# Scattering a graph network's edge-node rows while the node stage runs, with the node stage's own rows sent by indirect transfers

**Trace summary.** How to read it: one execution, slowest core, us unless ns; L and a number is a source line. 1 busy time by engine, 2 the same in 40 slices (tenths; PEclk the granted TensorE clock), 3 DMA queues, 4 the chain that set the end, 5 groups by cost and what they waited for, 6 DMA issues and landing times.

```text
span 8310.2 us, 71239 instructions
## 1 busy us (share of the span) xinstructions
PE 5591.7 (67%) x21165; PEld 2554.3 (31%) x21165; DVE 4685.0 (56%) x6907; ACT 2486.9 (30%) x4074; POOL 3329.1 (40%) x3604
## 2 busy tenths in 40 slices
PE   2997985434578455676767676666666799999940
PEld 1433443122233212222222222223445444444410
DVE  5563332133456566786868686873576466666640
ACT  1563332111133111111111111113321366666630
POOL 3777754565545332434434343436207100000026
PEclk9997887655568677888878788887788899999975
DMA  2003556897877677887879797974103000000000
GB/s 79 11 9 114 210 208 108 74 74 79 106 152 153 187 247 218 247 259 205 262 203 263 204 262 215 260 241 39 23 17 13 14 12 16 13 14 15 11 18 19
DMA packets 556165, 1012.61 MB, mean 122 GB/s; under 512 B 100880, under 2 KB 294692, under 8 KB 555398
## 3 DMA queue, kind: packets, MB, share of 16 engines
q1 hardware_dynamic: 449094, 949.91, 32.2%
q0 software_dynamic: 106688, 58.16, 18.9%
HBM read 804.42 MB, written 203.67 MB: 121 GB/s over the span
## 4 chain that ended last, share of the span: by engine, by line
PE 36%; DMA 19%; POOL 13%; issue 13%; DVE 12%; ACT 4%; SPq 1%; POOLq 0%; DVEq 0%; ACTq 0%
POOL gathered L844 7%; DMA gathered<-table,idx_slot 6%; PE ps L979 5%; DMA blocks<-net 5%; PE ps L1367 5%; DMA ring<-net 5%; PE ps L1041 4%; POOL pair_slot L844 2%; DVE ring L2169 2%; PE ps L1129 2%; PE ps L1130 2%; DMA table<-w 2%; POOL out_dram L963 2%; POOL last_of L859 2%; PE ps L1134 1%
## 5 line engine op out<-in xcount | busy, mean ns | idle before, releaser
L844 POOL DMA_INDIRECT gathered<-table,idx_slot x2156 | 2099.6, 974 | 1571.6 <-DVE ring L2169 896.3
L2169 DVE TENSOR_TENSOR ring<-ring,ps 128x1024 f32<-128x1024 f32 (+2 forms) x1008 | 1073.4, 1082 | 476.9 <-DMA ring<-net 434.2
L1041 PE MATMUL ps<-ring,mats 128*32 128x512 f32 (+2 forms) x4032 | 721.1, 663 | 382.7 <-DVE ring L2169 319.6
L979 PE MATMUL ps<-mats,gathered 128*128 128x128 f32 x1029 | 220.9, 359 | 819.3 <-DMA gathered<-table,idx_slot 778.5
L979 PE MATMUL ps<-mats,w 128*128 128x128 f32 x1324 | 304.9, 378 | 578.5 <-DVE w L2680 249.7
L958 POOL COPY idx_slot<-idx_run_end 128x16 int32<-128x16 int32 (+2 forms) x14 | 2.7, 196 | 1549.2 <-SPq L826 1531.4
L837 POOL COPY idx_slot<-idx_row 128x16 int32<-128x16 int32 (+2 forms) x154 | 33.3, 216 | 1134.9 <-SPq L559 1039.5
L979 PEld LDWEIGHTS ps<-mats,gathered 128*128 128x128 f32 x1029 | 149.1, 179 | 984.4 <-DMA gathered<-table,idx_slot 887.6
L2236 DVE SCALAR_TENSOR_TENSOR x_block<-ps,bias,blocks 128x512 f32<-128x512 f32 x300 | 224.6, 749 | 379.5 <-PE ps L1134 379.3
L1041 PEld LDWEIGHTS ps<-ring,mats 128*32 128x32 f32 x4032 | 157.0, 126 | 890.0 <-issue 548.3
L979 PEld LDWEIGHTS ps<-mats,w 128*128 128x128 f32 x1324 | 206.7, 190 | 677.8 <-issue 300.0
(11 more groups left out here) (294 smaller groups left out, 11911.1 us busy)
## 6 DMA issues: line engine op xcount, KB each, us to landing
ring<-net SPq DMA_DIRECT2D x792, 512.0 KB, 9.6
blocks<-net SPq DMA_DIRECT2D x264, 512.0 KB
net<-ring SPq DMA_DIRECT2D x176, 512.0 KB, 2.8
table<-w SPq DMA_DIRECT2D x165, 256.0 KB, 2.9
gathered<-table,idx_slot POOLq DMA_INDIRECT x2352, 4.7
ring<-net SPq DMA_DIRECT2D x144, 256.0 KB, 4.7
ring<-d_sp SPq DMA_DIRECT2D x122, 256.0 KB, 7.5
x_sp<-x_block SPq DMA_DIRECT2D x79, 256.0 KB, 8.3
```

The lines of the kernel that those rows point to most:

```text
L844: pool.indirect_dma_start(dests(k), None, rows, bass.IndirectOffsetOnAxis(ap=dst[:, k:k + 1], axis=0)).then_inc(done, 16)
L979: last = nc.tensor.transpose(dst[:, k * P:k * P + P], src[:, k * P:k * P + P], mat["ident"])
L1041: last = mm(message[t * D:t * D + D, 0:wd(i)], adders[2 * m + c], ring[slot][:, c * wd(i):(c + 1) * wd(i)], start=(m == 0 and c == 0), sto ...
L2169: v.tensor_tensor(pair, pair, state, ALU.mult).then_inc(sig["pr"][S_], 1)
```

**Starting point.**

- median of 3 runs: 8308.76 us (8304.67 to 8310.48)
- the profiled execution: 8311.99 us, span 8310.2 us
- PE busy: 5591.7 us, 67% of the span
- DVE busy: 4685.0 us, 56%
- ACT busy: 2486.9 us, 30%
- POOL busy: 3329.1 us, 40%

**Computes.**

```python
agg = segment_sum(x[src], dst, n)                  # every layer: gather rows by src, sum by dst
out = agg @ W_l.T + b_l + x @ W_r.T                # SAGE
for _ in range(6):                                 # the third network
    msg = einsum('ei,eio->eo', out[src], w_e)
    h = gru_cell(relu(segment_sum(msg, dst, n) + conv_bias), h)
    out = h
...
msg = einsum('eq,eqo->eo', tv, hp[src, etypes])    # the fourth
```

**Change tried.** P13 is moved in front of the late node stage. Its state blocks are loaded in one transfer into `h`, its buffers alternate between two, its rows are left in `scan`, and POOL scatters them from there, still block by block. The late node stage no longer stores with plain DMAs: for each lane of each pair SP loads the matching part of `last_of`, DVE makes 16 columns of row indices with two small operations (a node with a nonzero entry gets an index out of bounds, which the transfer skips), and POOL issues 16 indirect transfers of 128 rows. The early node stage stores as before. At the end POOL waits for all transfers of the late node stage. Hunks that only drop names or renumber a semaphore are left out below.

```diff
...
@@ -231,8 +231,11 @@
             add(table, s="tab_end carry", blocks=(1, 1))
         else:
             add_tab(table)
+    add("P13", d="head", alternate="of ot oc")
+    out["P13"].use(before, "ld_x", D_, 1, 1)
     add_nodes("N", NP - EARLY)
-    add("P13", d="head ld_x of ot oc scattered")
+    for c in range(LANES):
+        out["N"].use(before, "ld_x", c, 1, NP - EARLY)
     used = {key for q in out.values() for key in q.uses}
     return out, used
 
...
@@ -399,6 +402,11 @@
         run_len, run_none, quarter_of = sb("run_len", [P, 1]), sb("run_none", [P, 1]), sb("quarter_of", [P, 1])
         idx_first_run = sb("idx_first_run", [P, 1], I32)
         SET_DVE, SET_PE = 18, 5
+        SET_N = SET_DVE + 14
+        n_iota = sb("n_iota", [P, TILES])
+        n_none, n_idx = deg_small, slot_d
+        scattered_before = lambda c: gathered_by(halves(EB)[c], c) + 16 * (1 - c)
+        node_of = lambda n, c: (n * LANES + c) * WB * T
         quarter_steps = [(i, t) for i in range(EB) for t in range(T)]
         turn_of = lambda i, t: i * (T // 2) + t // 2
         quarter_rows = lambda t: slice(t * D, t * D + D)
...
@@ -675,11 +683,24 @@
                         if n:
                             ready(sp, "head", c, q.n("head", c, n - 1))
                         sp.dma_start(n_in[c].rearrange("p (q f) -> p q f", q=Q), rows(ins["x"], n, c)).then_inc(dma["ld_n"][c], 16)
+                def ends_in(n, c):
+                    if n:
+                        ready(sp, "oc", c, q.n("oc", c, n - 1))
+                    sp.dma_start(pair_slot[c][:], last_of[node_of(first + n, c):node_of(first + n, c) + WB * T, :]
+                                 .rearrange("(p k) two -> p k two", p=P)).then_inc(dma["ld_x"][c], 16)
+
                 load(0)
+                if name == "N":
+                    for c in range(LANES):
+                        ends_in(0, c)
                 for a, b, c_, d, done in periods(pairs):
                     if a is not None and a + 1 < pairs:
                         load(a + 1)
-                    if done is not None:
+                    if done is not None and name == "N":
+                        if done + 1 < pairs:
+                            for c in range(LANES):
+                                ends_in(done + 1, c)
+                    elif done is not None:
                         for c in range(LANES):
                             ready(sp, "oc", c, q.n("oc", c, done))
                             sp.dma_start(rows(out, done, c), n_out[c].rearrange("p (q f) -> p q f", q=Q)).then_inc(dma["st_out"][c], 16)
@@ -819,14 +840,14 @@
             tables("T11")
 
 
+            stored(sp, "st_x", D_, p_["P11"].last("st_x", D_) + 1)
+            sp.dma_start(h[D_][:], x_sp[D_]).then_inc(dma["ld_x"][D_], 16)
             pass_over(sp, "P12")
+            for par in (0, 1):
+                ready(sp, "of", par, p_["P13"].last("of", par))
             nodes("N", EARLY, NP - EARLY)
             for c in range(LANES):
-                stored(sp, "st_out", c, NP)
-            sp.sem_inc(s_nodes, 1)
-
-
-            pass_io("P13", x_load=(D_,))
+                stored(sp, "st_out", c, EARLY)
 
         @block.gpsimd
         def _(pool):
...
@@ -952,22 +973,35 @@
 
 
             q5 = p_["P13"]
-            pool.wait_ge(s_nodes, 1)
 
             def body(i, par, j):
+                ready(pool, "oc", par, q5.n("oc", par, j))
                 nc.gpsimd.tensor_copy(slot[par][:, 0:tl(i)], idx["run_end"][:, bass.ds(tb(i), tl(i))]).then_inc(s_slot, 1)
                 pool.wait_ge(s_slot, i + (slots[0] + 1))
                 settle(pool)
-                ready(pool, "oc", D_, q5.n("oc", D_, i))
                 for k in range(tl(i)):
                     pool.indirect_dma_start(out.rearrange("r (t f) -> (r t) f", t=T),
                                             bass.IndirectOffsetOnAxis(ap=slot[par][:, k:k + 1], axis=0),
-                                            db[D_][:, k * D:k * D + D], None, bounds_check=NODES - 1, oob_is_err=False
+                                            scan[:, bass.ds(col_of(i) + (1 + k * D), D)], None, bounds_check=NODES - 1, oob_is_err=False
                                             ).then_inc(s_scat, 16)
                 pool.wait_ge(s_scat, 16 * (tb(i) + tl(i)))
                 settle(pool)
-                pool.sem_inc(sig["scattered"][D_], 1)
             sweep(pool, EB, body)
+
+            qn = p_["N"]
+            for n in range(NP - EARLY):
+                for c in range(LANES):
+                    ready(pool, "oc", c, qn.n("oc", c, n))
+                    pool.wait_ge(s_set, SET_N + 2 * (n * LANES + c) + 2)
+                    settle(pool)
+                    for k in range(TILES):
+                        pool.indirect_dma_start(out.rearrange("r (t f) -> (r t) f", t=T),
+                                                bass.IndirectOffsetOnAxis(ap=n_idx[c][:, k:k + 1], axis=0),
+                                                n_out[c][:, k * D:k * D + D], None, bounds_check=NODES - 1, oob_is_err=False
+                                                ).then_inc(s_sc[c], 16)
+            for c in range(LANES):
+                pool.wait_ge(s_sc[c], scattered_before(c) + 16 * TILES * (NP - EARLY))
+                settle(pool)
 
         @block.tensor
         def _(pe):
...
@@ -1647,16 +1681,16 @@
 
 
             ready(pe, "carry", 0, p_["T12"].n("carry", 0, 0))
+            q = p_["P13"]
+
+            def body(i, par, j, q=q):
+                spent(pe, "oc", par, q.n("oc", par, j))
+                ready(pe, "of", par, q.n("of", par, j))
+                turn(fit(pB[par], i), w[0][par], q_of(i)).then_inc(sig["ot"][par], 1)
+            sweep(pe, EB, body)
+            for par in (0, 1):
+                ready(pe, "oc", par, q.last("oc", par))
             nodes("N", EARLY, NP - EARLY)
-
-
-            q = p_["P13"]
-
-            def body(i, par, j, q=q):
-                spent(pe, "oc", D_, q.n("oc", D_, i))
-                ready(pe, "of", D_, q.n("of", D_, i))
-                turn(fit(pB[D_], i), w[0][D_], q_of(i)).then_inc(sig["ot"][D_], 1)
-            sweep(pe, EB, body)
 
         @block.scalar
         def _(act):
@@ -2030,17 +2064,13 @@
             pass_over(act, "P12")
 
 
+            q = p_["P13"]
+
+            def body(i, par, j, q=q):
+                ready(act, "ot", par, q.n("ot", par, j))
+                f(scan[:, bass.ds(col_of(i) + 1, wd(i))], fit(pB[par], i), ACT.Copy).then_inc(sig["oc"][par], 1)
+            sweep(act, EB, body)
             nodes("N", EARLY, NP - EARLY)
-
-
-            q = p_["P13"]
-            stored(act, "st_out", D_, NP)
-
-            def body(i, par, j, q=q):
-                ready(act, "ot", D_, q.n("ot", D_, i))
-                spent(act, "scattered", D_, q.n("scattered", D_, i))
-                f(fit(db[D_], i), fit(pB[D_], i), ACT.Copy).then_inc(sig["oc"][D_], 1)
-            sweep(act, EB, body)
 
         @block.vector
         def _(dve):
@@ -2259,8 +2289,20 @@
                 def leave(n, c):
                     if n is not None:
                         ready(dve, "ot", c, q.n("ot", c, n))
-                        stored(dve, "st_out", c, first + n)
-                        v.tensor_copy(n_out[c], gate_b[c]).then_inc(sig["oc"][c], 1)
+                        if name != "N":
+                            stored(dve, "st_out", c, first + n)
+                            v.tensor_copy(n_out[c], gate_b[c]).then_inc(sig["oc"][c], 1)
+                        else:
+                            step = SET_N + 2 * (n * LANES + c)
+                            landed(dve, "ld_x", c, q.n("ld_x", c, n))
+                            v.tensor_scalar(n_none[c][:], pair_slot[c][:, :, 0:1].rearrange("p k a -> p (k a)"), 0.0, float(BIG),
+                                            ALU.not_equal, ALU.mult).then_inc(s_set, 1)
+                            if n:
+                                dve.wait_ge(s_sc[c], scattered_before(c) + 16 * TILES * n)
+                            v.tensor_copy(n_out[c], gate_b[c]).then_inc(sig["oc"][c], 1)
+                            dve.wait_ge(s_set, step + 1)
+                            v.scalar_tensor_tensor(n_idx[c][:], n_none[c][:], float(node_of(first + n, c)), n_iota[:], ALU.add, ALU.add
+                                                   ).then_inc(s_set, 1)
 
                 def variance(at, small, arrived, done, n):
                     if n is not None:
@@ -2511,6 +2553,9 @@
                 v.scalar_tensor_tensor(run_len[:], run_len[:], float(T), quarter_of[:], ALU.mult, ALU.add).then_inc(s_set, 1)
                 dve.wait_ge(s_set, SET_DVE + 5)
                 v.tensor_tensor(idx_first_run[:], run_len[:], run_none[:], ALU.add).then_inc(s_set, 1)
+                for k in range(TILES):
+                    last = v.tensor_scalar(n_iota[:, k:k + 1], ends[:, 0, 0:1], 4.0, float(k - 16), ALU.mult, ALU.add)
+                last.then_inc(s_set, 1)
 
```

(28 more changed lines are left out.)

**Predicted.** PE was taken to pace the node stage and POOL's indirect transfers the last pass. The sum was 8309 - 302 + 25 + 8 + 52 = 8092 us, range 8060 to 8150.

**Outcome.** The kernel now needs 2.3% less time.

The changed kernel takes 8121.81 us (median of 8 runs, 8099.21 to 8134.99) against 8310.73 us before (8 runs, 8302.39 to 8316.17). The ratio is 0.9769, 95% interval 0.9757 to 0.9780: faster by 2.3%. The profiled execution has a span of 8121.0 us.

The account below looks back on a forecast made before the run.

Parts of the forecast that it names:

- 302 us of edge scatter: End of the kernel: the tail behind the node stage's last lane copy, about 302 us, moves to POOL under that stage.
- The arithmetic in front: Before the late node stage: 14 blocks on DVE at about 1.45 us, with waits and the last block's turn about 25 us.
- Inside the node stage: Late node stage: 76 small index operations on DVE, most hidden behind PE, add 8 us; POOL's 608 transfers keep up.
- The rival: Node stage: transfers take POOL twice as long, a pair 80 us against 70, time near 8525 us; slower given chance 0.04.
- The catching up: Start of late node stage: edge scatter ends near 6800, some 25 us behind the first copy; POOL catches up within a pair.
- The tail: End: POOL still has the last pair's 32 transfers and part of the one before to issue, about 52 us, plus landing.
- the landing: End of the kernel: landing of the last transfers, added to the about 52 us of issuing without its own size.

**Why the prediction was right, and which of its terms were off.**

The forecast was 8092 us in a range of 8060 to 8150, from this sum: 302 us of edge scatter leave the end, 25 us of arithmetic come in front, 8 us inside the node stage, 52 us of transfers behind it. The kernel took 8121.8 us against 8310.7, ratio 0.9769 (0.9757 to 0.9780): 189 us gained of 217 forecast. The mechanism was right, and the range was wide enough for the terms that were too small.

**The main cause.** Before, 196 indirect transfers stood at the end while PE, DVE and ACT were all but idle, and POOL had been idle for 1531 us of node stage in front of them. The change puts them under that stage. Two kernels show what that is worth, both with the arithmetic in front, alternating buffers and plain stores in the node stage: with the edge scatter behind the stage it took 8334.7 us, 1.0016 times the time before (1.0006 to 1.0025), and with it under the stage 8045.7 us in the same series, 0.9672 times (0.9657 to 0.9687). So the overlap is worth 289 us, and no gain is left without it. The indirect stores of the node stage, which keep the edge nodes' rows from being overwritten, give about 81 of these us back (0.9769 against 0.9672), and the arithmetic moved in front about 13 (the 1.0016). This step of the prediction was right.

**Why the edge scatter is slow at all.** Each transfer costs POOL about 0.97 us and 0.30 until the next, and nothing in front of it matters much: with all rows ready beforehand, 196 of them and the waits between the 14 blocks still took about 280 us. The Trainium skill, "DMA: Bandwidth & Descriptors", section "SWDGE vs HWDGE vs iDMA", says that for DMAs issued from GpSimd a core of that engine computes the descriptors in software. The traces fit that, as POOL is busy 0.97 us (median) for each transfer of 128 rows of 128 B; what it does in that time they do not show.

**The arithmetic in front** was put at 25 us and cost 20.6 (225.1 us from the end of P12 to the first late copy before, 245.7 after). DVE's part runs as forecast. Groups of DVE in the changed kernel, 6516 to 6540 us:

```profile
L2129 DVE SCALAR_TENSOR_TENSOR gathered<-first,carry,scan 128x512 f32<-128x512 uint8 x11 | 8.2, 745 | 0.0
L2724 DVE TENSOR_TENSOR w<-h,gathered 128x512 f32<-128x512 f32 x11 | 7.6, 692 | 0.4
```

Nothing waits there.

**Inside the node stage** 8 us were set aside for 76 small index operations. They cost nothing that shows: with 608 indirect transfers and these operations, but no edge transfers, the stage from its first late copy to that of the last but one pair took 1250.1 us, and with plain stores and none of them 1250.0 in one kernel and 1246.6 in another, so at most some 3 us. The rival, that the stage's traffic doubles POOL's time for a transfer, did not come about: the mean in the stage is 1.046 us against 0.978 at the end of the kernel before, 7% longer. Its price of 8525 us was also too low by its own terms: with POOL behind from 6517 us on, 285 us doubled and 19 pairs at 80 us end at 8607. Nor did the transfers lower PE's pace: 74.75 us a pair, the interval seen most, is the same before and after.

**The catching up was the first mis-sized step.** The prediction had the edge scatter end 25 us behind the first copy and be caught up "within a pair". It took 298 us instead of 285, mostly because its transfers were slower under the node stage (201.6 us busy against 190.7 with the other engines idle), and ended at 6817 against a first copy (DVE's move of a lane's block into its row buffer) at 6762.5, 55 us behind, and the second pair's two copies waited 2.3 and 12.7 us for their row buffers. With the edge transfers left out both waits were gone and the stage was 16.9 us shorter (1250.1 against 1267.0). The other 2 us are mostly a pair at a lower clock, 79.4 us against 77.7. The stage as a whole grew by 23.5 us over the kernel before. The remaining 6.6 of them do not need indirect transfers: with plain stores and the scatter behind, the stage also took 1250.0 us against 1243.5. With plain stores and the scatter under it, it took 1246.6, so part of this may be chance, and its cause stays open.

**The tail was the second, and the larger.** 52 us were forecast behind the stage's last arithmetic; it is 77 us (8044 to 8121). The step that failed is the count of transfers still to issue: the last pair's 32 and a part of the one before, which at 1.25 us each makes some 42. The forecast took a pair as 70 us throughout, which is the mean of 1258 us over 18. But the pairs are not alike: in the steady part lane 0's copies are mostly 74.75 us apart, and at the pipeline's end, in the trace of the kernel before, 64.3, 49.3 and 13.4 us, against 41 us that POOL needs for a pair's 32. Only 14 us lie between lane 0's copy of the last but one pair (8029.6) and the last arithmetic. So when the arithmetic ended POOL had begun ten of the last 64 transfers, and 54 were left. They take 70 us, and 6 more pass from the last one's end at 8115.1 to the span's end, with the landing that the forecast named and gave no price. The 12 transfers more (15 us), these 6, and 1.31 instead of 1.25 us from one to the next make up the 25. Half of the transfers for these two pairs saved 44.0 us of the trace between that copy and the end; plain stores brought the same stretch from 91.4 to 17.8 us. Here too the count of POOL's transfers behind the last copies is the cost, and not the waits for row buffers, which DVE spends with nothing left to do.

The errors add up: -4 in front, -8 for the index operations, +17 for the catching up, +7 for the rest of the node stage, +25 for the tail, and -8 because P12 ended earlier in the profiled run, give 8092 + 29 = 8121 us, the profiled span. The last -8 no term of the forecast stands for, and it is luck as far as the traces show: what the change itself brought was forecast 37 us too low.

**What to carry to other kernels.**

Work that keeps one engine busy at the end, while another stage leaves that engine idle, can be worth moving under that stage even if the stage must then give up a cheap store for a dearer one: here 302 us went, and 77 came back as a tail, 21 in front and 24 in the stage, of which some 7 are not explained. When stores move to a slow issuer, count what it still has to issue when a software pipeline drains: the last periods were short here (13 us between the last two pairs in the kernel before, against 41 for the issuer), so it fell behind there in spite of 473 us of slack in the stage. A mean period over the whole stage hides this. Check the other end in the same way: an issuer that starts with a backlog makes the first buffers wait.

**What the runs showed of the hardware.**

An indirect transfer of 128 rows of 128 B occupied POOL for 0.97 us, with 0.30 us until the next. In a busy chip some took longer. At the end of the kernel before, where the other engines were all but idle, the mean was 0.978 us. Under the node stage, where DVE and ACT were busy 0.6 of the time and PE 0.9, the median stayed at 0.973 us but the mean was 1.046. Of the changed kernel's 804 transfers 269 took over 1.0 us, and DVE was busy for 92% of their time, against 45% of the others'. ACT was busy for 60% of either. The 54 transfers that began after the arithmetic had ended took 0.97 us each. So the longer ones go with DVE's work; whether DVE's work is what holds them up was not tried.

TensorE's granted clock dips in some pairs whatever the stores are. In the run with plain stores and the scatter behind, the windows by pair (span, PE, PEld, DVE, ACT, POOL, clock, DMA share, GB/s) show it:

```profile
6852.00:6927.00 75.00, 69.34 (x242) 31.41 (x241) 47.50 (x77) 49.60 (x77) 0.00 (x0) 1.00 0.04 15
6927.00:7004.00 77.00, 71.15 (x238) 33.04 (x237) 46.67 (x73) 48.66 (x76) 0.00 (x0) 0.95 0.04 14
```

The copies of these two pairs are 74.8 and 77.7 us from the next, the second with part of its time at the lower of the two levels, 1.2 instead of 2.4 GHz. The changed kernel had its pair of 79.4 us at a mean of 0.93, right behind the waits of 12.7 us. Leaving out those with a wait for a row buffer, intervals of 77 us and more occur two or three times in the late stage of each run after the change and once in the trace of the kernel before, which fits the 6.6 us left over above; what triggers them was not tried.
